# A decoder layer with routed experts: last stage in plain token order, rank 0 first, and the self-attention loop written out

### What is the reference?

```python
# x (32, 56, 128), context (32, 1500, 128); 16 heads of 8; 8 experts of width 512
x = x + self_attention(layernorm(x))             # causal, softmax over up to 56 keys
x = x + cross_attention(layernorm(x), context)   # rope; query t sees keys t-64..t, so only context[:, 0:56]
flat = layernorm(x).reshape(1792, 128)
topv, topi = top_k(flat @ gate_w + gate_b, 2)
we = softmax(topv)                               # weight of the two chosen experts, 0 for the others
x = x + sum_e we[:, e] * (gelu(flat @ w1[e] + b1[e]) @ w2[e] + b2[e])
```

### Which lines change?

Results are numbered by token (`token_of`, worked out by seven small POOL instructions at step 18), so partition p holds tokens 14p to 14p+13, all 128 partitions are used, and the last stage has 14 rows for each partition in place of 16. `x2`, which lies in attention's order, goes through DRAM into that order: two stores of 896 KB together at tile 13, one load into the free `x1` at tile 31, both on ACT's queue. At the end each queue loads its half of the partitions: rank 0 in two pieces of seven rows, then rank 1 in pieces of 4, 4, 4 and 2. The residual is added to rank 0 as its pieces land, and a piece of rank 1 then needs one add before its store. The stored pieces are runs of up to four rows in place of single rows. In `attention_steps` the loop's eight units are emitted one after another.

```diff
             for u in range(-4, 2):
                 step(u, u)
-            step(2, 2)
-            step(3, 3)
-            with eng.Fori(0, 4) as i:
-                step(i * 2 + 4, 4)
-                step(i * 2 + 5, 5)
-            for u in range(12, ATT_END):
+            for u in range(2, ATT_END):
                 step(u, u)
...
-        def load_outputs(eng, b):
+        def load_outputs(eng, half):
             all_sent(eng)
             eng.wait_ge(f_set, 2)
             yv = ybuf.rearrange("(r p n) d -> p r n d", r=2, p=P)
+            lanes = slice(P // 2 * half, P // 2 * (half + 1))
+            for n in range(2):
+                at = slice(RUN // 2 * n, RUN // 2 * (n + 1))
+                eng.dma_start(y[lanes, 0, at, :], yv[lanes, 0, at, :]).then_inc(f_y0[n], 16)
             for n in range(QUARTERS):
-                eng.dma_start(y[SPAD * b:SPAD * b + SEQ, :, quarter(n), :], yv[SPAD * b:SPAD * b + SEQ, :, quarter(n), :]).then_inc(f_y[n], 16)
...
+                eng.dma_start(y[lanes, 1, quarter(n), :], yv[lanes, 1, quarter(n), :]).then_inc(f_y[n], 16)
...
+        def add_residual(ops, eng, n, at, first):
+            eng.wait_ge(f_y0[n], 32)
+            ops.tensor_tensor(y[:, 0, at, :], y[:, 0, at, :], x1[:, at, :], ALU.add).then_inc(first, 1)
+
+        def add_outputs(ops, eng, n, at, first, second):
+            eng.wait_ge(f_y[n], 32)
+            if n == 0:
+                eng.wait_ge(f_add1, 2)
+                eng.wait_ge(f_pool1, 2)
             ops.tensor_tensor(y[:, 1, at, :], y[:, 0, at, :], y[:, 1, at, :], ALU.add).then_inc(second, 1)
 
-        def store(eng, b):
-            ov = out.rearrange("(n b) t d -> b t n d", b=2)
+        def store(eng, half):
+            ov = out.rearrange("b t d -> (b t) d").rearrange("(p n) d -> p n d", p=P)
...
+        def move_residual(eng, r):
+            if r == 13:
+                eng.wait_ge(s_res, UNITS)
+                xv = x2buf.rearrange("(n b t) d -> b t n d", b=2, t=SEQ)
+                for b in range(2):
+                    eng.dma_start(xv[b], x2[SPAD * b:SPAD * b + SEQ, :, :]).then_inc(f_kept, 16)
+            if r == 31:
+                eng.wait_ge(f_kept, 32)
+                eng.wait_ge(s_res, UNITS)
+                eng.dma_start(x1[:, 0:RUN, :], x2buf.rearrange("(p n) d -> p n d", p=P)).then_inc(f_residual, 16)
...
+            add_residual(nc.vector, dve, 0, slice(0, 5), f_add1)
+            add_residual(nc.vector, dve, 1, slice(7, 12), f_add1)
...
+            add_residual(nc.gpsimd, pool, 0, slice(5, 7), f_pool1)
+            add_residual(nc.gpsimd, pool, 1, slice(12, 14), f_pool1)
```

More of the change, by code:

```diff
@@ L37 @@
 YROWS = PAIRS * P
+TOKENS = BATCH * SEQ
+RUN = TOKENS // P
 TILES = (2 * BATCH * SEQ + EXPERTS * (P - 1)) // P
@@ L57, in build @@
         key_blocks = nc.dram_tensor("key_blocks", [2, P, 2 * HH * SEQ], FP32, kind="Internal").ap()
-        ybuf = nc.dram_tensor("expert_out", [2 * YROWS, DIM], FP32, kind="Internal").ap()
+        ybuf = nc.dram_tensor("expert_out", [2 * TOKENS, DIM], FP32, kind="Internal").ap()
+        x2buf = nc.dram_tensor("residual", [TOKENS, DIM], FP32, kind="Internal").ap()
         early = sb("early", [P, P + HH + HH * SEQ])
@@ L116, in build @@
         x2 = sb("x2", [P, PAIRS, DIM])
+        token_of = sb("token_of", [P, PAIRS, 2])
+        lane_of = sb("lane_of", [P, 3])
         context = sb("context", [P, 2, DIM])
@@ L286, in build @@
         m_down, m_bias, m_out, m_tags = (sem(f"m_{n}") for n in ("down", "bias", "out", "tags"))
+        f_y0 = [sem(f"f_first{n}") for n in range(2)]
         f_y = [sem(f"f_y{n}") for n in range(4)]
-        f_set = sem("f_set")
+        f_set, f_kept, f_residual, f_ids = sem("f_set"), sem("f_kept"), sem("f_residual"), sem("f_ids")
         f_add1, f_add2, f_pool1, f_pool2, f_out = (sem(f"f_{n}") for n in ("add1", "add2", "pool1", "pool2", "out"))
@@ L404, in quarter @@
         def quarter(n):
-            return slice(PAIRS // QUARTERS * n, PAIRS // QUARTERS * (n + 1))
+            return slice(4 * n, min(4 * n + 4, RUN))
         POOL_PADS = 3
@@ L420, in load_outputs, with own_rows @@
             yv = ybuf.rearrange("(r p n) d -> p r n d", r=2, p=P)
+            lanes = slice(P // 2 * half, P // 2 * (half + 1))
+            for n in range(2):
+                at = slice(RUN // 2 * n, RUN // 2 * (n + 1))
+                eng.dma_start(y[lanes, 0, at, :], yv[lanes, 0, at, :]).then_inc(f_y0[n], 16)
             for n in range(QUARTERS):
-                eng.dma_start(y[SPAD * b:SPAD * b + SEQ, :, quarter(n), :], yv[SPAD * b:SPAD * b + SEQ, :, quarter(n), :]).then_inc(f_y[n], 16)
[L424 to L430, removed]
+                eng.dma_start(y[lanes, 1, quarter(n), :], yv[lanes, 1, quarter(n), :]).then_inc(f_y[n], 16)
+        def own_rows(n, on_pool):
+            at = quarter(n)
+            return slice(at.stop - 1, at.stop) if on_pool else slice(at.start, at.stop - 1)
+        def add_residual(ops, eng, n, at, first):
[6 more added lines that the diff above has]
+                eng.wait_ge(f_pool1, 2)
             ops.tensor_tensor(y[:, 1, at, :], y[:, 0, at, :], y[:, 1, at, :], ALU.add).then_inc(second, 1)
-        def store(eng, b):
-            ov = out.rearrange("(n b) t d -> b t n d", b=2)
+        def store(eng, half):
+            ov = out.rearrange("b t d -> (b t) d").rearrange("(p n) d -> p n d", p=P)
+            lanes = slice(P // 2 * half, P // 2 * (half + 1))
             for n in range(QUARTERS):
@@ L438, in store @@
                 eng.wait_ge(f_pool2, n + 1)
-                eng.dma_start(ov[b, :, quarter(n), :], y[SPAD * b:SPAD * b + SEQ, 1, quarter(n), :]).then_inc(f_out, 16)
+                eng.dma_start(ov[lanes, quarter(n), :], y[lanes, 1, quarter(n), :]).then_inc(f_out, 16)
+        def move_residual(eng, r):
[8 more added lines that the diff above has]
+                eng.dma_start(x1[:, 0:RUN, :], x2buf.rearrange("(p n) d -> p n d", p=P)).then_inc(f_residual, 16)
         block = ctx.enter_context(nc.Block())
@@ L874, in tile_step @@
                     nc.scalar.copy(xgt[:, 1 - par, :], bank(TILE_IN, (1 - par) * P, (2 - par) * P)).then_inc(m_xtc, 1)
+                move_residual(act, r)
                 if 0 <= r < TILES:
@@ L1187, in _ @@
             program(dve, step, tile_step, DVE_ORDER)
+            dve.wait_ge(f_residual, 16)
+            add_residual(nc.vector, dve, 0, slice(0, 5), f_add1)
+            add_residual(nc.vector, dve, 1, slice(7, 12), f_add1)
             for n in range(QUARTERS):
-                dve.wait_ge(f_y[n], 16 * 2)
-                add_outputs(nc.vector, dve, n, slice(0, OWN), f_add1, f_add2)
+                add_outputs(nc.vector, dve, n, own_rows(n, False), f_add1, f_add2)
         @block.gpsimd
@@ L1256, in set_up_late @@
                     nc.gpsimd.tensor_copy(tri[:], trif).then_inc(s_tri, 1)
+                    first = dest_ids[:, 0, 0:1]
+                    nc.gpsimd.tensor_scalar(lane_of[:, 0:1], first, 1.0 / PAIRS, None, ALU.mult).then_inc(f_ids, 1)
+                    nc.gpsimd.tensor_tensor(token_of[:, :, 0], dest_ids[:, :, 0], first.broadcast_to([P, PAIRS]), ALU.subtract).then_inc(f_ids, 1)
+                    pool.wait_ge(f_ids, 2)
+                    nc.gpsimd.tensor_scalar(lane_of[:, 1:2], lane_of[:, 0:1], float(SPAD), float(SPAD - SEQ), ALU.is_ge, ALU.mult).then_inc(f_ids, 1)
+                    nc.gpsimd.tensor_scalar(token_of[:, :, 1], token_of[:, :, 0], float(2 * SEQ), None, ALU.mult).then_inc(f_ids, 1)
+                    pool.wait_ge(f_ids, 4)
+                    nc.gpsimd.tensor_tensor(lane_of[:, 2:3], lane_of[:, 0:1], lane_of[:, 1:2], ALU.subtract).then_inc(f_ids, 1)
+                    pool.wait_ge(f_ids, 5)
+                    nc.gpsimd.tensor_tensor(token_of[:, :, 0], token_of[:, :, 1], lane_of[:, 2:3].broadcast_to([P, PAIRS]), ALU.add).then_inc(f_ids, 1)
+                    pool.wait_ge(f_ids, 6)
+                    nc.gpsimd.tensor_scalar(token_of[:, :, 1], token_of[:, :, 0], float(TOKENS), None, ALU.add).then_inc(f_ids, 1)
+                    pool.wait_ge(f_ids, 7)
             def next_keys(u, r):
@@ L1319, in step @@
                     wait(pool, r_sent[ring], sent_before(q, r, R_XN))
-                    nc.gpsimd.tensor_copy(rows[:, ring, :, :, DIM + 1], dest_ids[:, bass.ds(q * 2, 2), :]).then_inc(r_ids, 1)
+                    nc.gpsimd.tensor_copy(rows[:, ring, :, :, DIM + 1], token_of[:, bass.ds(q * 2, 2), :]).then_inc(r_ids, 1)
                 q = group(u, r, R_SLOT)
@@ L1342, in tile_step @@
                         ybuf, bass.IndirectOffsetOnAxis(ap=dest[:, n:n + 1], axis=0), outrow[:, n, :], None,
-                        bounds_check=2 * YROWS - 1, oob_is_err=False).then_inc(sent_sem(r - 1), 16)
+                        bounds_check=2 * TOKENS - 1, oob_is_err=False).then_inc(sent_sem(r - 1), 16)
             program(pool, step, tile_step, POOL_ORDER)
@@ L1348, in _ @@
             all_sent(pool)
+            pool.wait_ge(f_residual, 16)
```

(5 more changed lines are left out.)

### Where does the old version spend its time?

How to read it: one execution, slowest core, us unless ns; L and a number is a source line. 1 busy time by engine, 2 the same in 40 slices (tenths; PEclk the granted TensorE clock), 3 DMA queues, 4 the chain that set the end, 5 groups by cost and what they waited for, 6 DMA issues and landing times. The chain is left out here.

```text
span 317.9 us, 10325 instructions
## 1 busy us (share of the span) xinstructions
PE 261.7 (82%) x3166; PEld 206.9 (65%) x3182; DVE 206.4 (65%) x775; ACT 182.2 (57%) x532; POOL 163.7 (51%) x211
## 2 busy tenths in 40 slices
PE   5899899999999999878888886866967999999300
PEld 5657476676767676656665555655957999999200
DVE  5458777777778887788878675463762665555141
ACT  1378778878767667656566674424333766667100
POOL 7599555465652322475563734425672455555352
PEclk9979999999999999999999997759695999999855
DMA  5995300000044534233334210031131222221183
GB/s 152 267 337 143 119 0 0 0 0 9 3 113 124 142 88 132 80 98 87 97 95 117 66 55 24 24 67 55 48 94 51 61 60 64 61 59 40 24 254 82
DMA packets 26284, 26.97 MB, mean 85 GB/s; under 512 B 7601, under 2 KB 19685, under 8 KB 26244
## 3 DMA queue, kind: packets, MB, share of 16 engines
q1 hardware_dynamic: 22166, 20.71, 23.5%
q0 software_dynamic: 2304, 3.98, 3.6%
q10 hardware_dynamic: 1774, 1.78, 1.9%
HBM read 19.40 MB, written 7.78 MB: 85 GB/s over the span
## 5 line engine op out<-in xcount | busy, mean ns | idle before, releaser
L1341 POOL DMA_INDIRECT expert_out<-outrow,dest x35 | 34.3, 979 | 33.5 <-DVE weight L1169 24.9
L1213 POOL DMA_INDIRECT expert_slots<-rows,slot x32 | 32.0, 999 | 31.7 <-DVE slot L1058 24.9
L745 PE MATMUL ps<-xgt,w_now 128*128 128x128 f32 x280 | 42.3, 299 | 6.0 <-issue 5.4
L784 ACT ACTIVATE probs<-shifted 128x448 f32<-128x448 f32 x64 | 36.8, 576 | 17.7 <-DVE shifted L911 17.5
L565 PE MATMUL ps<-early,probs 128*128 128x128 f32 x256 | 41.5, 284 | 4.2 <-issue 2.0
L906 DVE TENSOR_REDUCE top<-ps 128x16 f32<-128x896 f32 x32 | 34.9, 1090 | 13.4 <-PE ps L557 13.3
L745 PEld LDWEIGHTS ps<-xgt,w_now 128*128 128x128 f32 x280 | 38.2, 212 | 6.9 <-issue 5.6
L789 ACT COPY pt<-ps 128x512 f32<-128x512 f32 x64 | 37.5, 585 | 6.3 <-PE ps L565 4.8
L911 DVE TENSOR_TENSOR shifted<-ps,top 128x448 f32<-128x448 f32 x64 | 39.5, 620 | 2.0 <-DVE top L906 0.2
L880 ACT ACTIVATE hidt<-ps,w_now 128x128 f32<-128x128 f32 x140 | 40.2, 376 | 0.1
L763 PE MATMUL ps<-w,hidt 128*128 x280 | 39.2, 285 | 0.0
(11 more groups left out here) (184 smaller groups left out, 537.5 us busy)
## 6 DMA issues: line engine op xcount, KB each, us to landing
kbd<-key_blocks SPq DMA_DIRECT2D x16, 448.0 KB
w<-in_w SPq DMA_DIRECT2D x1, 2048.0 KB, 8.4
later_rows<-expert_slots SPq DMA_DIRECT2D x25, 65.0 KB
context<-in_ctx SPq DMA_DIRECT2D x32, 28.0 KB
key_blocks<-y SPq DMA_DIRECT2D x2, 448.0 KB, 3.0
key_blocks<-qkt SPq DMA_DIRECT2D x32, 28.0 KB
y<-expert_out SPq DMA_DIRECT2D x4, 224.0 KB
y<-expert_out ACTq DMA_DIRECT2D x4, 224.0 KB
```

The lines of the kernel that those rows point to most:

```text
L745: last = nc.tensor.matmul(hidden(par, c), w1_now[:, r % 4, c * P:(c + 1) * P], xgt[:, par, :], start=True, stop=True)
L784: nc.scalar.activation(probs[:, h, :, 0:SEQ], shifted[:, h, :, :], ACT.Exp).then_inc(s_exp, 1)
L1213: nc.gpsimd.indirect_dma_start(slots, bass.IndirectOffsetOnAxis(ap=slot[:, ring, 2 * n + rank:2 * n + rank + 1], axis=0), rows[:, ring, n, ...
L1341: nc.gpsimd.indirect_dma_start(ybuf, bass.IndirectOffsetOnAxis(ap=dest[:, n:n + 1], axis=0), outrow[:, n, :], None, bounds_check=2 * YROWS ...
```

### What were the times without the change?

| | before |
|---|---|
| time, median of 3 runs | 319.66 us (316.72 to 323.92) |
| the profiled execution | 319.63 us |
| its span | 317.9 us |
| busy: PE, PEld | 261.7 us (82%), 206.9 us (65%) |
| busy: DVE, ACT, POOL | 206.4 (65%), 182.2 (57%), 163.7 us (51%) |
| mean DMA rate over the span | 85 GB/s |
| the last 17.6 us | loads of `expert_out`, adds, stores of `out` |

### What was expected?

The end was taken as bound by transfers and then adds, the loop stage by PE. Gains of 1.5 + 0.6 + 0.6 less 0.4 gave 2.3 us off 319.66, so 317.4 us, 8 in 10 between 314.0 and 320.2.

### Did it help?

New time over old: 1.0122, so slower.

The changed kernel takes 322.57 us, median of 10 runs (319.90 to 323.45), against 319.93 us for the kernel before in its 10 runs: ratio 1.0122, 95% interval 1.0073 to 1.0171. It is slower by about 1.2%; forecast were 317.4 us. The profiled execution took 321.52 us with a span of 319.8 us, against 319.63 and 317.9 us.

What follows compares the result with a forecast made beforehand.

Steps and rivals of the forecast that it cites:

- What is added lies mostly in slack: Expert stage and cross-attention: the residual's 1.8 MB through DRAM and seven POOL instructions mostly cost nothing; 0.4 us charged.
- The residual as the way to the other side: Last tiles: the residual's load at tile 31 delays row loads and scatters, costing some 3 us, ending near 321 us.
- The stores should follow the loads without that hole: End: with rank 0 added early, rank 1 pieces need one add, so DMA engines don't fall idle before stores; 1.5 us gained.
- 0.6 us for longer runs: End: stores in runs of 2 KB in place of 512 bytes should gain some more, put at 0.6 us.
- The loop, 0.6 us: Self-attention loop: writing out the units saves a round's branch, 0.16 us four times, so 0.6 us comes off PE.
- POOL's seven small instructions, which could hold up one unit: Cross-attention: seven small added POOL instructions can hold up one unit; covered by the 0.4 us charged for all added work.

### Why was the prediction wrong?

The forecast was 317.4 us, 2.3 us faster; measured were 322.57 us, a ratio of 1.0122 (1.0073 to 1.0171), slower. The main cause is the store of the residual to DRAM at tile 13, all at once. It puts 1,820 packets, mostly single rows of 512 bytes, on the DMA engines in one burst of some 5 us, and eight tiles of the expert network then lose 5.13 us: tiles 14 to 21 take 20.60 us in place of 15.47, in one execution of each kernel. With the store and the load of the residual left out they take 15.47 us again and the kernel 315.34 us, 0.993 of the kernel before. With the same store in eight pieces, one at each of tiles 7 to 14, they take 15.74 us and the kernel 317.54 us, 0.9948.

Step by step:

- **"What is added lies mostly in slack", charged with 0.4 us for the residual's way through DRAM: this step failed.** By the times it costs some 6 us. It argued from a mean rate of 59 GB/s in the expert stage, and a mean says nothing of a burst. From about 252.2 to 257.0 us the store kept the DMA engines at seven to nine tenths, and three delays of that time show in the trace. Issuing the two transfers took ACT 0.93 us; its next activation came after 0.77 us of idling, PE waited 0.46 us for it, and tile 14 lost 0.7 us. PE's load of an expert's number into a register took 0.82 us in place of 0.30, PE's next instruction came behind it, and tile 15 lost 0.5 us. And a scatter took 6.15 us in place of 2.1 and held DVE until 257.99, as a tile's place for its results is free again only when the scatter of four tiles earlier has landed; before the change DVE waited for scatters 0.2 us in all over the stage. PE didn't feel this last delay at once: tiles 16 and 17 take 1.89 and 1.90 us, as before. The Trainium skill, "DMA: Bandwidth & Descriptors", section "Issuing engines are not separate DMA queues", says that transfers from the SP, ACT and POOL queues end on the same 16 DMA engines and interleave there. The trace agrees, since a store on ACT's queue held up a scatter of POOL's, to 6.15 us, and a row load of SP's, issued at 251.69 us, to 3.9 in place of some 1.8.
- **Most of the loss came later, and its path isn't shown.** The largest piece, 2.4 us, came at tile 18, when ACT and DVE idled up to 264.6 and 264.8 us, more than 7 us behind the burst. By the kernel's code and the semaphores' records they waited for PE: for its transposition of the next tile's rows and for its down-projection. The trace puts the ends of these matmuls at 261.93 and 262.83 us, but their semaphores at 264.53 and 264.62; for the transpositions of the tiles around it the two agree within 0.03 us. The rows of that transposition are recorded as landed by 260.15 us, and between 262.0 and 263.0 us no DMA packet moved at all, so a row load isn't what was missing; what held PE or its report back is open. Waits of ACT of 1.9 to 6.6 us without a named releaser stand at some of the first nine tiles in every kernel here, before the change too (6.62 us up to 240.45). One this late stands only in the kernel with the whole store at tile 13, and neither without the traffic nor with it spread, in one execution of each; that the loss isn't a chance of the profiled execution is seen from the times of all runs, by which the traffic costs some 6 us. PE had idled 2.37 us there, and its granted clock then stood at 0.50, the level of 1.2 GHz, from 266.6 to 269.9 us, where tiles 19 and 20 lost another 1.6 us: over 246 to 275 us it averaged 0.94 of full, against 1.00 without the traffic.
- **The residual as the way to the other side: the wrong transfer was named.** The prediction priced a delay by the load at tile 31 at 3 us. That load takes 0.92 MB in 144 packets, in long runs. DVE waits 1.53 us for a scatter behind it, up to 296.47 us, but no time is lost by it: tiles 31 to 34 start 1.9 to 2.1 us apart, and the last scatter is issued 4.70 us after the last tile's start, against 4.76 before. The store moves the same bytes in 1,820 packets, at a time when many tiles are still to come.
- **"The stores should follow the loads without that hole", 1.5 us, and 0.6 us for longer runs, a term that rested on no row: of the 2.1 us, 0.7 us were measured.** From the first load's issue to the end the changed kernel takes 16.9 us against 17.6, in one execution of each. The stores, in longer runs, move 248 to 310 GB/s once they run, where the last ones before moved 76 to 191, but they start later: rank 0's second half landed at 309.26 us, 6.35 us after the first load's issue, POOL then took 1.36 us for its two rows of the residual, started on rank 1 at 310.86 us, and the first store was issued at 311.77 us. The DMA engines fell to two and one tenths for 1.65 us in between. Putting rank 0 first thus replaced the wait for two adds by a wait for half the loads. The times show no gain here: the whole change with the store in eight pieces measures 0.9948 of before, without the residual's traffic 0.9930, and the written-out loop alone 0.9942, each with an interval of about 0.4 to 0.55% either way.
- **The loop, 0.6 us: right sign, mis-sized.** The 0.16 us between the two spacings of 4.78 and 4.94 us was taken for the price of a round, as if the shorter one were free of it. Written out, every unit takes 4.65 us; a round of the loop costs 0.42 us, and eight units 1.64 us in the changed kernel. Written out alone, the loop took the kernel to 316.54 us, 0.9942 of before. The Trainium skill, "Advanced Engine Details and Errata", section "Control Flow Timing", gives about 108 ns for a compare-and-branch and 51 ns for a plain branch; an estimate from that page is 0.16 us for a round, if it holds one of each. The measurement, 0.42 us, decides: a round costs more than its branches, and even the unit without the branch was 0.13 us longer inside the loop.
- **POOL's seven small instructions, which could hold up one unit: not seen.** Without the residual's traffic but with these, tile 14 starts at 251.73 us; with the loop alone written out, and without them, at 252.15.

In sum, from the traces: 5.1 us lost in the eight tiles, less 1.6 for the loop, 0.7 at the end and 0.9 that arose elsewhere ahead of tile 14 (2.56 - 1.64) gives 1.9 us, the growth of the span. The cause of the 0.9 is open; from 205 to 246 us the granted clock averaged 0.71 in the execution before and 0.83 in the one after. By the ratios the residual's traffic costs 1.9% (1.0122 over 0.9930), 6 us; the intervals are about half a per cent wide on either side.

### What carries over to other kernels?

A transfer that nobody waits for still has a price where scatters and row loads run beside it: look at the length of its burst in the DMA view, and at how long its issue keeps an engine from its own work, not at the mean rate of the stage. Look, too, at the engines' own register loads while it runs. Cut it into pieces, one for each tile. Longer runs may help too, but no run here varied them alone. The price of a hardware loop can't be read from the difference between its own units, as both can carry a part of it; here the kernel with the loop written out showed it. And before the order of loads is changed, look at which landing will then release the first store.

### What was not expected of the hardware?

The same 0.92 MB went out as 1,820 packets in about 5 us and came back as 144 packets in about 3.4 us (from 292.4 to 295.8 us), with different traffic beside them, and the price was quite different: with the first, eight tiles lost 5.1 us; behind the second DVE waited 1.53 us for a scatter, and the tiles went on 1.9 to 2.1 us apart. And though the burst had ended at 257 us, the largest loss came at 262 to 265 us, several tiles later, with a half-clock stretch of PE on top: the tile where the time is lost need not be the tile where its cause lies. Nor did the burst slow transfers alone: an engine's load of one number into a register, 0.30 us elsewhere in the stage, took 0.82 us on PE and 0.95 on DVE while it lasted.
